# Local attention block: TensorE and ScalarE start ahead of VectorE's set-up, and the Gelu table load moves to the steps that have gates

### What is the reference?

```python
qkv = x @ Wqkv
q, k = l2norm(q) * qs, l2norm(k) * ksc      # per head; 1/norm is exp(-0.5 * ln(sum of squares))
q = q * cos * scale + rotate_half(q) * sin * scale
k = k * cos / scale + rotate_half(k) * sin / scale
sim = where(mask, -max, einsum('bhwie,bhwje->bhwij', bq, bk2) * 8)
out = einsum('bhwij,bhwje->bhwie', softmax(sim), bv2)
x = x + out @ Wo
xn = (x - mu) / sqrt(var + 1e-5) * g + bln
a, gate = split(xn @ W1 + b1, 2)
x = x + a * gelu(gate) @ W2 + b2
```

### What does the change do?

TensorE's and ScalarE's wait for the set-up goes from the start of the block to the first place that reads one of the constants: on ScalarE the first norm root, on TensorE the product that opens the score banks, which itself moves from ahead of the pipeline to the first turning of rotated q and k. The job that loads the Gelu table, which ran with stage 0 (steps 0 to 47), runs with stage 4 (steps 4 to 51), where the gates are. It keeps its place in the list.

```diff
         @block.scalar
         def _(act):
-            act.wait_ge(set_done, SET)
-
...
             def norm_roots(l, b, u, t):
                 T = 2 * half(l, b, u) + t
+                if T == 0:
+                    act.wait_ge(set_done, SET)
                 act.wait_ge(n2_ready, T + 1)
...
                 run(3, take_p, 2)
-                run(0, use_gelu)
+                run(4, use_gelu)
                 run(2, take_v, 1, 5)
...
+            def open_scores():
+
+                pe.wait_ge(set_done, SET)
+                for par in range(2):
+                    last = pe.matmul(ps[:, PB_S + par, :], ident_bf[:, :], wmask[:, 0, :, :].rearrange("p w j -> p (w j)"), start=True, stop=True)
+                last.then_inc(scores_open, 1)
+
             def turn_qk(l, b, u, t, g):
                 T = 2 * half(l, b, u) + t
+                if T == 0 and g == 0:
+                    open_scores()
                 pe.wait_ge(rotated, T + 1)
...
-            pe.wait_ge(set_done, SET)
-            for par in range(2):
-                last = pe.matmul(ps[:, PB_S + par, :], ident_bf[:, :], wmask[:, 0, :, :].rearrange("p w j -> p (w j)"), start=True, stop=True)
-            last.then_inc(scores_open, 1)
             all_halves(pe, 5, work)
```

### Where does the old version spend its time?

How to read it: one execution, slowest core, us unless ns; L and a number is a source line. 1 busy time by engine, 2 the same in 40 slices (tenths; PEclk the granted TensorE clock), 3 DMA queues, 4 the chain that set the end, 5 groups by cost and what they waited for, 6 DMA issues and landing times. The chain is left out here.

```text
span 1945.7 us, 78119 instructions
## 1 busy us (share of the span) xinstructions
PE 1814.2 (93%) x31832; PEld 1276.3 (66%) x31832; DVE 1403.5 (72%) x3018; ACT 1574.8 (81%) x3117; POOL 1526.5 (78%) x795
## 2 busy tenths in 40 slices
PE   7899646899999999999999999999999999999996
PEld 5566423567667776767676777767776767666765
DVE  3489543678777777777777778777777777777754
ACT  5467656998888888898888888888888888988873
POOL 2289849788888888888888888889888888878840
PEclk8799767999999999999999999999999999999998
DMA  3600000001011301012110122010121010110111
GB/s 94 183 1 1 1 22 19 25 23 44 25 44 32 88 25 44 22 41 81 32 34 25 44 62 58 25 44 22 44 79 44 22 44 25 53 35 25 44 35 33
DMA packets 50211, 79.90 MB, mean 41 GB/s; under 512 B 13211, under 2 KB 35533, under 8 KB 49101
## 3 DMA queue, kind: packets, MB, share of 16 engines
q1 hardware_dynamic: 49181, 73.95, 13.8%
q10 hardware_dynamic: 528, 1.05, 0.2%
q0 software_dynamic: 160, 0.00, 0.0%
HBM read 23.48 MB, written 3.57 MB: 14 GB/s over the span
## 5 line engine op out<-in xcount | busy, mean ns | idle before, releaser
L1220 POOL TENSOR_TENSOR rot<-raw,tab 128x1024 f32<-128x1024 f32 x192 | 453.0, 2359 | 211.8 <-DVE raw L1301 158.1
L1638 PE MATMUL ps_l<-wqkv,xT 128*128 128x512 f32 x1152 | 582.6, 609 | 14.5 <-ACT raw L1475 6.4
L1222 POOL TENSOR_TENSOR raw<-raw,tab 128x1024 f32<-128x1024 f32 x192 | 453.6, 2362 | 15.1
L1272 DVE TENSOR_REDUCE ps_l<-sq 128x8 f32<-128x512 f32 x384 | 263.4, 691 | 111.0 <-ACT sq L1469 110.6
L1469 ACT ACTIVATE sq<-ps_l 128x512 f32<-128x512 f32 x384 | 231.4, 602 | 47.2 <-PE ps_l L1638 43.9
L1638 PEld LDWEIGHTS ps_l<-wqkv,xT 128*128 128x128 f32 x1152 | 192.7, 194 | 108.1 <-issue 53.0
L1646 PE MATMUL ps_l<-ident,rot 128*128 128x128 f32 x1536 | 240.3, 280 | 21.5 <-POOL rot L1228 14.3
L1646 PEld LDWEIGHTS ps_l<-ident,rot 128*128 128x128 f32 x1536 | 178.2, 142 | 97.9 <-issue 63.3
L1301 DVE TENSOR_TENSOR raw<-raw,ps_l 128x1024 f32<-128x1024 f32 x192 | 229.6, 1217 | 5.4
L1227 POOL TENSOR_TENSOR rot<-rot,raw 128x1024 f32<-128x1024 f32 x96 | 226.6, 2360 | 7.5
L1475 ACT ACTIVATE raw<-ps_l 128x512 f32<-128x512 f32 x384 | 226.3, 603 | 6.2 <-POOL rot L1228 6.2
(11 more groups left out here) (228 smaller groups left out, 3514.6 us busy)
## 6 DMA issues: line engine op xcount, KB each, us to landing
vs<-v_l SPq DMA_DIRECT2D x48, 390.0 KB, 4.0
vs<-v_l SPq DMA_DIRECT2D x120, 130.0 KB, 3.3
vs<-v_l SPq DMA_DIRECT2D x48, 260.0 KB, 4.1
wqkv<-in_wqkv SPq DMA_DIRECT2D x6, 1536.0 KB, 7.8
lwo<-in_lwo SPq DMA_DIRECT2D x48, 64.0 KB
vw_flat<-vw_rows SPq DMA_DIRECT2D x4, 616.0 KB
vw<-vw_flat SPq DMA_DIRECT2D x4, 576.0 KB, 4.2
lw<-in_w SPq DMA_DIRECT2D x6, 341.0 KB
```

Source lines behind the costliest of these rows:

```text
L1220: pool.tensor_tensor(w, r, tab[:, u, 2 * k, t:t + 1, :].broadcast_to([P, HEADS, DH]), ALU.mult).then_inc(rot_step, 1)
L1222: pool.tensor_tensor(r, r, tab[:, u, 2 * k + 1, t:t + 1, :].broadcast_to([P, HEADS, DH]), ALU.mult).then_inc(rot_step, 1)
L1272: dve.tensor_reduce(n2[:, t, 8 * j:8 * j + 8], sq[:, i % NSQ, :].rearrange("p (h d) -> p h d", d=DH), X_AXIS, ALU.add).then_inc(n2_done, 1)
L1638: pe.matmul(ring("project", t, j), xT[:, b, c0:c0 + P], w, start=True, stop=True).then_inc(proj_made if j < 4 else values_projected[t], 1)
```

### How fast was the old version?

| what | value |
|---|---|
| median of 3 runs | 1945.67 us (1940.86 to 1946.1) |
| the profiled execution | 1947.56 us, span 1945.7 us |
| PE busy (whole span) | 1814.2 us, 93% |
| ACT busy | 1574.8 us, 81% |
| POOL busy | 1526.5 us, 78% |
| DVE busy | 1403.5 us, 72% |

### Faster or slower?

Change in run time: -1.1%.

The changed kernel took 1923.1 us (median of 5 runs, 1920.3 to 1928.28) against 1945.67 us before. The ratio is 0.9887, 95% interval 0.9873 to 0.9902: 19 to 25 us less, 22.6 us by the medians. The profiled execution took 1921.45 us.

The account below looks back on a forecast made before the run. TensorE was taken to bound the kernel from step 5 on, and a latency chain paced by GpSimd's rotation the fill. Start 7, fill 9 and drain 2 sum to 18 us: 1945.67 - 18 = 1927.7 us, range 1918 to 1937.

Parts of the forecast that it names:

- The start: Block start up to GpSimd's first rotation: sums about 5.2 us earlier, table loads some 1.8 us more, 7 us in all.
- The fill: Filling steps: GpSimd's waits behind roots give 7 us, step 4's layer norm and single loads about 2 us; 9 us.
- The steps between: From step 5 on, ahead of the drain: bound by TensorE and left alone by the change, no gain.
- The drain: Last steps: four loads between TensorE's gates and Gelu move ahead of that wait; 2 of 5.1 us counted.
- The other side: Fill and steps 48 to 51: lower TensorE clock, later Gelu load delaying a copy; about 1950 us, chance of slower 0.01.

### Why was the prediction right, and which term was too small?

The forecast was 1927.7 us, 18 us less; measured were 1923.1 us, 22.6 us less, within the range of 1918 to 1937 us. The main cause is the table loads in the steps that fill the pipeline (steps 0 to 3, in which the last stages have no work yet): a Gelu table that nobody needed was loaded there, and Ln and Exp behind it had to load theirs again in the middle of the chain. With the early Gelu loads alone left out, and the waits for the set-up and the drain as before, the kernel took 1930.12 us beside 1947.05 us, ratio 0.9917 (0.99 to 0.9933). With the two waits alone moved it took 1945.52 us (0.9986), with the drain's loads alone moved 1944.69 us (0.999).

**The start, forecast at 7 us: right at that place.** TensorE had idled 5.87 us for VectorE's masks, and two loads stood in the first norm root. GpSimd's first rotation came 7.20 us earlier, measured from the set-up's first instruction: VectorE's first sums of squares were ready 5.2 us earlier (forecast 5.2 us), and the root without its loads gave 2.0 us (forecast 1.8 us). With the waits alone moved the rotation came 4.71 us earlier, with the fill's loads alone left out 2.87 us. VectorE had to finish the set-up first in either kernel, as the forecast said: after the change its first sum began at 265.26 us, the moment the masks were done, with squares ready.

**The fill, forecast at 9 us: mechanism right, size too small.** This is the term that missed: from the first to the ninth tile's rotation the change measured 14.1 us, and 15.4 us with the fill's loads alone left out. The forecast counted three waits of GpSimd, each behind a norm root with a pair of loads (one for Ln, one for Exp), at 1.8 + 2.6 + 2.6 = 7 us. Those three gave 1.78 + 3.59 + 3.13 = 8.5 us. Everything else was put at "about 2 us" and gave 5.6 us: the waits of 1.85, 1.10, 0.92 and 1.28 us, ahead of the second part of a tile or of a tile between, went to 0.60, 0, 0.35 and 0, and the wait of 5.09 us ahead of the ninth tile went to 3.70 us. Those smaller waits ended on VectorE too, but their chain ran on past the root: ScalarE copies k for the scores after it. In the kernel before, TensorE's scores at 324.82 us waited 2.02 us for such a copy, and VectorE then waited 4.17 us for the scores:

```profile
324.82 1.17 PE L1666 MATMUL ps_l<-kT_l,qT 64*32 64x64 f32 x64 [2.02 <-ACT kT_l L1509]
```

```profile
329.14 0.69 DVE L1318 TENSOR_REDUCE mx_l<-ps_l 128x8 f32<-128x512 f32 x1 [4.17 <-PE ps_l L1666]
```

Only behind their maximum did VectorE, at 330.48 us, scale what GpSimd waited for until 331.77 us. So one pair of loads delayed GpSimd twice, by way of the root and by way of the scores. This is read from the trace and was not isolated in a run.

**By cause and not by place, part of the close sum is luck.** The forecast put 5.2 us down to the two waits and 1.8 + 9 = 10.8 us to the loads of the fill. Alone, the two waits were worth 1.5 us by the medians, 2.7 us by the ratio (0.6 to 4.9), and the loads of the fill 16.9 us by the medians, 16.2 us by the ratio (13.0 to 19.5). The waits were counted too high and the loads too low, and the two errors offset each other. Why the waits' gain of 4.7 us at the first rotation shows so little in the timed runs stays open.

**That the loads' place counts, and not ScalarE's share of busy time: shown.** With 8 loads in the first four steps, all beside the root, the stretch from the first to the ninth tile's rotation took 121.61 us; with none it took 120.75 us; with 24, of which 16 in roots, 136.11 us. In time the kernel with the 8 loads took 1931.66 us beside 1930.12 us with none. GpSimd's own work is the floor: 8 tiles of 6 operations of 2.36 us, 113 us.

**The steps between: no change, as forecast.** The lead was 21.32 us at the ninth tile and 21.45 us at the last; from one profile to another it changed by up to 1.9 us there.

**The drain, forecast at 2 of 5.1 us: right in sum, half of it by luck.** It measured 2.4 us, all in step 50, the last but one. From the layer norm to the first Gelu of that step the kernel gained 2.77 us: the load gave 1.35 us, and TensorE's clock, 1.00 in place of 0.78 over the stretch, about the rest. In the last step the moved load gave nothing, since TensorE's own products ended last, as forecast: in the chain of waits before they are one piece of 5.33 us that runs past the Gelu load and the gates. That holds for products as slow as in these two profiles (5.31 and 5.46 us). Where they took 4.48 us, in the kernel with the waits alone moved, the chain that ended last ran through the load, and the next products began 6.11 us after the first of them, against 5.42 us where the loads had been moved and the products took 4.22 us; so this load too can be worth up to 0.7 us.

**The other side.** It was feared that the earlier start would lower TensorE's clock in the fill. From the third to the fifth tile it was 0.80 after and 0.75 before, from the fifth to the seventh 0.94 and 0.90. But with the fill's loads left out and no earlier start it was 0.85 and 1.00, and the fifth to the seventh tile took 28.99 us against 30.35 us with the whole change. The clock alone does not explain that, as a kernel with the loads beside the root took 30.25 us at 1.00; whether the earlier start costs a little in the fill was not settled.

**What one load costs.** The Trainium skill, page "ScalarE: Activation LUTs", section "What ACT_TABLE_LOAD costs", puts a switch of table at 1283 ns for the load and about 1380 ns of drain, 2.66 us together. The traces here have the 1283 ns, but no drain beside it: in the first root of the kernel before, a copy ends at 275.45 us, the load starts at 275.47 us and ends at 276.75 us, and Ln starts at 276.76 us. Here the measurement decides: a load costs 1.3 us. The same page of the Trainium skill, section "Table sets: the hidden batching unit", advises to order calls by set and says that Ln and Exp share one. The traces agree for the sets that this kernel names by hand: behind such a load no Ln or Exp needs another. They differ where the compiler placed the loads: 8 at the norms' Ln and 8 more at the Exp right behind, so that an Ln and Exp pair behind an early Gelu table cost 2.57 us.

### What carries over to other kernels?

In a pipeline that is filled step by step, look in the profile for what runs before its stage has work: in the full steps here TensorE was busy 33.0 of 33 us and ScalarE's loads stood beside it, but in the steps that were only partly filled the 4 early Gelu loads called up 20 more, 16 of them in the middle of a chain. Count what ends each wait of the engine that paces the fill, the short ones too, and follow the chain past the instruction that was delayed to the next engine's order of work. Here loads were cheap beside a chain and dear inside one: 8 loads beside it cost 0.9 us in the fill, 24 that stood mostly inside it 15.4 us.

### What did the runs show of the hardware?

**The drain varies with TensorE's granted clock by more than the change moved it.** From the last rotation's last operation to the last addition, the four profiled kernels with the Gelu loads late in the drain took 74.9, 75.3, 76.9 and 78.4 us, at mean granted clocks over it of 0.93, 0.93, 0.93 and 0.89. The two with the loads moved took 72.1 and 72.5 us, both at 0.95; so the order agrees with the gain by the move, but the spread of 3.5 us among the first four is larger than the gain of 2.4 us. In step 50 six products (12 passes) took 3.62 us at the lower clock before and 2.87 us after. A full clock is 2.4 GHz, half of it 1.2 GHz, and the means are mixtures of the two. TensorE had done nearly the same ahead of that step in both: 22.11 us of work in 24.60 us before and 21.90 us in 24.00 us after, at a granted clock of 1.00; then the clock fell in one and held in the other. A profile of one execution can't resolve a gain of 2 us in such a stretch. The kernel with the two waits alone moved led by 6.8 us after four steps and by 1.5 us (medians) to 2.7 us (ratio) in the timed runs; part of that is of this size, and more was not settled.

**Two loads for one pair.** Behind the early Gelu table a norm root made two loads of 1283 ns, one for Ln and one for Exp 1.54 us later, although a table that the kernel itself loads by hand serves both: behind it none of the 96 roots of the changed kernel needed another. Nor did the pair leave such a table behind, since the second root of a step, with no Gelu load since the first, made two loads again. ScalarE in the kernel before, the first two roots and the next Gelu load (L1556):

```profile
275.47 1.28 ACT L1491 ACT_TABLE_LOAD   x1
...
277.01 1.28 ACT L1493 ACT_TABLE_LOAD   x1
...
285.97 1.28 ACT L1491 ACT_TABLE_LOAD   x1
...
287.51 1.28 ACT L1493 ACT_TABLE_LOAD   x1
...
289.41 1.28 ACT L1556 ACT_TABLE_LOAD   x1
```

The pairs stand in the profile as 8 and 8 loads. All 16 went once no Gelu table was loaded ahead of them, and also where the table for both was loaded by hand right behind Gelu's.
